# Exps and reciprocals of standard heads in another order, and a pair's rests as P6, P7, P4

**Trace summary.** How to read it: one execution, slowest core, us unless ns; L and a number is a source line. 1 busy time by engine, 2 the same in 40 slices (tenths; PEclk the granted TensorE clock), 3 DMA queues, 4 the chain that set the end, 5 groups by cost and what they waited for, 6 DMA issues and landing times.

```text
span 835.2 us, 13347 instructions
## 1 busy us (share of the span) xinstructions
PE 820.1 (98%) x4310; PEld 693.1 (83%) x4310; DVE 533.3 (64%) x1301; ACT 453.8 (54%) x1098; POOL 444.1 (53%) x321
## 2 busy tenths in 40 slices
PE   9999999999999999999999999999999999899997
PEld 7788888888888888888888888888888888787876
DVE  5976486934443494747574576776767776656674
ACT  4745364646354564646453666767676764545332
POOL 0187436361625455352712566777767776544365
PEclk9999999999999999999999999999999999999999
DMA  6365769866363628687679897878878788432011
GB/s 251 132 226 200 275 228 351 297 240 219 135 217 133 222 81 279 224 304 282 247 290 292 283 362 243 290 252 289 277 264 286 247 284 281 151 124 64 1 38 64
DMA packets 105827, 186.35 MB, mean 223 GB/s; under 512 B 8480, under 2 KB 50592, under 8 KB 105760
## 3 DMA queue, kind: packets, MB, share of 16 engines
q1 hardware_dynamic: 105760, 185.52, 63.7%
HBM read 114.71 MB, written 70.78 MB: 222 GB/s over the span
## 4 chain that ended last, share of the span: by engine, by line
PE 87%; DVE 6%; ACT 3%; POOL 3%; issue 2%; POOLq 0%; ACTq 0%; DVEq 0%
PE chain L1686 10%; PE chain L1688 10%; PE chain L1687 10%; PE extra L1686 8%; PE extra L1688 7%; PE extra L1687 7%; PE chain L1870 6%; PE chain L1835 5%; PE extra L1914 4%; PE extra L1920 4%; PE extra L1917 4%; PE extra L1847 3%; ACT probs L989 2%; PE extra L1884 2%; PE extra L1890 1%
## 5 line engine op out<-in xcount | busy, mean ns | idle before, releaser
L710 POOL TENSOR_TENSOR w_lo<-w_raw,w_hi 128x1024 fp32r<-128x1024 f32 x33 | 81.9, 2481 | 195.9 <-ACT w_hi L854 195.9
L989 ACT ACTIVATE probs<-probs,neg_max 128x128 f32<-128x128 f32 x256 | 99.4, 391 | 39.1 <-DVE neg_max L1402 38.9
L746 POOL TENSOR_TENSOR probs<-probs,prob_scale 128x512 f32<-128x512 f32 x64 | 66.6, 1040 | 84.5 <-DVE prob_scale L1413 83.1
L854 ACT ACTIVATE w_hi<-w_raw 128x1024 fp32r<-128x1024 f32 x59 | 62.4, 1059 | 70.6 <-PE extra L1688 59.2
L1686 PE MATMUL chain<-t_hi,w_hi 128*128 128x512 f32 x256 | 100.0, 391 | 0.0
L1688 PE MATMUL chain<-t_hi,w_lo 128*128 128x512 f32 x256 | 99.6, 389 | 0.0
L1687 PE MATMUL chain<-t_lo,w_hi 128*128 128x512 f32 x256 | 99.6, 389 | 0.0
L738 POOL TENSOR_TENSOR full_bias<-mask_bias,pos_bias 128x1024 f32<-128x1024 f32 x32 | 76.6, 2393 | 40.8 <-DVE neg_max L1402 20.6
L1686 PE MATMUL extra<-t_hi,w_hi 128*128 128x512 f32 x192 | 74.9, 390 | 0.0
L1687 PE MATMUL extra<-t_lo,w_hi 128*128 128x512 f32 x192 | 74.7, 389 | 0.0
L1688 PE MATMUL extra<-t_hi,w_lo 128*128 128x512 f32 x192 | 74.7, 389 | 0.0
(11 more groups left out here) (219 smaller groups left out, 2067.9 us busy)
## 6 DMA issues: line engine op xcount, KB each, us to landing
w_ring<-wo_scr SPq DMA_DIRECT2D x35, 512.0 KB, 5.8
kT<-k_scr SPq DMA_DIRECT2D x32, 512.0 KB, 4.0
qT<-q_scr SPq DMA_DIRECT2D x32, 512.0 KB, 5.5
v<-v_scr SPq DMA_DIRECT2D x32, 512.0 KB, 4.6
v_scr<-dve_out SPq DMA_DIRECT2D x48, 256.0 KB, 4.2
k_scr<-dve_out SPq DMA_DIRECT2D x48, 256.0 KB, 2.5
q_scr<-dve_out SPq DMA_DIRECT2D x48, 256.0 KB, 4.0
wo_scr<-t_sum SPq DMA_DIRECT2D x20, 512.0 KB, 3.4
```

Of the source, the lines that this page charges most:

```text
L710: pool.tensor_tensor(w_lo[i][:, :], w_from[i][:, :], w_hi[i][:, :].bitcast(F32), ALU.subtract).then_inc(w_lo_made[i], 1)
L989: ins = act.activation(probs[p][:, b, :], probs[p][:, b, :], ACT.Exp, bias=neg_max[:, p, b:b + 1], scale=-1.0, accum_out=sums[:, p, b:b + 1])
```

**Starting point.**

- time, median of 3 runs: 836.87 us (836.77 to 836.97)
- profiled execution: 836.98 us, span 835.2 us
- PE busy: 820.1 us, 98% of the span
- DVE busy: 533.3 us, 64%
- ACT busy: 453.8 us, 54%
- POOL busy: 444.1 us, 53%
- granted clock of TensorE, mean: 0.999 of full speed

**Task.**

```python
def ref(x, ctx):                       # x 8x128x512, ctx 8x128x512, H = 32 heads of 128
    z = layernorm(x)
    q, k, v = rmsnorm(z) * ln_w @ w_q.T, ctx @ w_k.T, ctx @ w_v.T
    score = softmax(where(mask, q @ k.T + position_bias, -inf))   # per batch and head, 128x128
    x = x + tanh(g_xattn) * (z + (score @ v) @ w_out.T)
    y = layernorm(x)
    return x + tanh(g_ffn) * (y @ W_base.T + b_base + top2_experts(y))   # 8 experts of rank 16
```

**Modification.** For heads by whole products, ScalarE takes the second half's exps of head h + 2 between the two copies of the transposed probabilities of head h + 1, where they stood at the end of the step; VectorE takes their reciprocals right behind the second half's bias and minimum, ahead of the adds at the end of the same step, where they stood at the start of the next step. For heads by seven products the order of these stays. On GpSimd the low parts ("rests") of a pair's sums are made as P6, P7, P4 in place of P6, P4, P7, and the waits on their counter follow. The helpers in_forms and last_in_forms give the same places as the expressions they replace for the turns used here.

```diff
+REST_STEPS = (S_P5, S_P6, S_P7, S_P4)
...
+def of_rest(count, i):
+
+    return len(REST_STEPS) * count + REST_STEPS.index(i) + 1
...
 (GpSimd)
                 if second:
-                    for i in (S_P4, S_P7):
+                    for i in REST_STEPS[2:]:
                         sum_lo(h - 1, i)
...
 (ScalarE, keep_b12)
-                    act.wait_ge(sum_lo_made, of_sum(count - 1, S_P7))
+                    act.wait_ge(sum_lo_made, of_rest(count - 1, S_P7))
...
 (ScalarE, each head)
                 first_half_rounded(h)
+                ahead = 0 < h and h + 2 < H
                 if h + 1 < H:
                     copy_probsT(h + 1, 0)
+                if ahead and not by_seven(h):
+                    exp_scores(h + 2, 1)
+                if h + 1 < H:
                     copy_probsT(h + 1, 1)
                 second_half_rounded(h)
-                if 0 < h and h + 2 < H:
+                if ahead and by_seven(h):
                     exp_scores(h + 2, 1)
...
 (VectorE, sum_p5; sum_p6, sum_p4 and TensorE's put_unit likewise)
-                    dve.wait_ge(sum_lo_made, of_sum(count - 1, S_P4))
+                    dve.wait_ge(sum_lo_made, of_rest(count - 1, S_P4))
...
 (VectorE, each head)
-                if 1 < h and h + 1 < H:
+
+                early = 1 if before and before[0][0] == "unit" else 0
+                if summed and h + 1 < H:
                     prob_scales(h + 1, 1)
-
-                early = 1 if before and before[0][0] == "unit" else 0
                 for item in before[:early]:
                     add_out(item)
...
                 first_half_rest(h)
                 if ahead:
                     negate_and_max(h + 2, 1)
+                    if not by_seven(h):
+                        prob_scales(h + 2, 1)
                 for item in behind:
                     add_out(item)
```

More of the change, by code:

```diff
@@ L103, in of_sum, with in_forms, last_in_forms @@
     return len(SUM_STEPS) * count + SUM_STEPS.index(i) + 1
+def of_rest(count, i):
+    return len(REST_STEPS) * count + REST_STEPS.index(i) + 1
 WORK = [item for n in range(len(TURNS)) for item in work_behind(n)]
 COUNT = {item: m for m, item in enumerate(WORK)}
+def in_forms(n):
+    return n % 2 == 0 if n < BY_SEVEN[0] else (n - BY_SEVEN[-1]) % 2 == 0
+def last_in_forms(which):
+    return max(n for n in range(BY_SEVEN[0]) if in_forms(n) == which)
 def done_with(n):
@@ L117, in form_table @@
     place, free = {}, {}
-    freed_at = {k: done_with(0) if k < 4 else done_with(1) if k in WO_PLACES else 0 for k in range(FORM_PLACES)}
+    freed_at = {k: done_with(last_in_forms(True)) if k < 4 else done_with(last_in_forms(False)) if k in WO_PLACES else 0
+                for k in range(FORM_PLACES)}
     for n in BY_SEVEN:
@@ L350, in piece_place @@
                 j = i - FIRST_OF[TURN_OF[i]]
-                if TURN_OF[i] % 2 == 0:
+                if in_forms(TURN_OF[i]):
                     return w_ring[j][:, 0, :].bitcast(F32R), w_ring[j][:, 1, :].bitcast(F32R)
@@ L360, in attn_place @@
             j = h - FIRST_OF[TURN_OF[h]]
-            both = forms if TURN_OF[h] % 2 == 0 else attn_std
+            both = forms if in_forms(TURN_OF[h]) else attn_std
             return both[:, 2 * j, :], both[:, 2 * j + 1, :]
@@ L538, in load_form @@
                 else:
-                    sp.wait_ge(out_projected, done_with(0))
+                    sp.wait_ge(out_projected, done_with(last_in_forms(True)))
                 if k == 0:
@@ L1016, in attn_rounded @@
                 if TURN_OF[h] == BY_SEVEN[-1] + 1:
-                    act.wait_ge(out_projected, done_with(1))
+                    act.wait_ge(out_projected, done_with(last_in_forms(False)))
                 elif TURN_OF[h] > 1:
@@ L1443, in sum_p6 @@
                 if count > 0:
-                    dve.wait_ge(sum_lo_made, of_sum(count - 1, S_P6))
+                    dve.wait_ge(sum_lo_made, of_rest(count - 1, S_P6))
                 dve.scalar_tensor_tensor(out=kept_s2[:, :], in0=attended[1][:, :], scalar=-1.0, in1=kept_s1[:, :],
@@ L1451, in sum_p4 @@
                 dve.wait_ge(sums_made, of_sum(count, S_P6))
-                dve.wait_ge(sum_lo_made, of_sum(count, S_P5))
+                dve.wait_ge(sum_lo_made, of_rest(count, S_P5))
                 dve.scalar_tensor_tensor(out=kept_s1[:, :], in0=kept_s2[:, :], scalar=-1.0, in1=attended[0][:, :],
@@ L1906, in put_unit @@
                 else:
-                    pe.wait_ge(sum_lo_made, of_sum(last_pair, i))
+                    pe.wait_ge(sum_lo_made, of_rest(last_pair, i))
                 todo = list(turn) if turn else []
```

**Estimate beforehand.** The prediction took TensorE to bound the kernel behind the projections; 9.8 us of new waits less 3.8 us of old ones and 1.0 us for kept_s gave +5.0 us, so 841.9 us, range 838.0 to 845.0 us.

**Effect.** New time over old: 1.0122, so slower.

The changed kernel takes 847.30 us (median of 5 runs, 844.99 to 848.94) beside 836.87 us (836.46 to 837.27): a ratio of 1.0122, 95% interval 1.0106 to 1.0138. It is slower, by 10.4 us where 5.0 were forecast, and above the forecast's upper end of 845.0 us. The profiled execution took 848.94 us (span 847.1 us), the slowest of the five, with a mean granted clock of 0.993.

What follows compares the result with a forecast made beforehand.

Steps and rivals of the forecast that it cites:

- TensorE is the bound, so time changes only where it waits: Behind the projections, TensorE busy 98% of the span: time changes only where it comes to wait or stops waiting.
- The waits at the start of heads 26 to 29 go: Four waits for an add into acc behind reciprocals, 4.8 us: about 3.8 us back, some 0.4 us stays.
- The forecast's other side: Adds at the end of heads 24 to 29 have more slack than read: about 832 us; faster had chance 0.14.
- The moved reciprocals hold up an add: End of heads 24 to 29: first add done 3.2 us after the copy's start; 5.4 + 4.4 = 9.8 us lost.
- The same sum in head 24: End of head 24, first item a whole tile or unit: copy's start plus 3.2 us, 1.1 us lost.
- the low part P7 ahead of P4 wins 1 us: On GpSimd: keep_b12 goes one product earlier, winning 1 us of the 1.5 us of waits for kept_s.
- The sum, 9.8 - 3.8 - 1.0: Whole kernel: 9.8 us of new waits, less 3.8 us of old waits and 1.0 us for kept_s, gives +5.0 us.

**Why the prediction was right in its sign and too small.**

The main cause of the measured 10.4 us is that VectorE takes the moved reciprocals ahead of the adds at the end of a step. Those adds free the banks that TensorE's next items need, and the reciprocals wait for exps that ScalarE can start only behind the first copy of transposed probabilities. With the reciprocals put behind the adds, and everything else of the change kept, the kernel took 831.75 us beside 836.88 us before, and 847.30 us with them ahead.

The step of the prediction that failed is its first, that time changes only where TensorE waits: it put nothing for the clock at which TensorE runs behind a wait. In the profiled execution the low clock cost about 5.1 us beside waits that grew by 6.0 us, where the forecast was +5.0 us in all.

- *TensorE is the bound, so time changes only where it waits.* Half right. In the heads its waits for adds went from 4.8 us to 11.6 us; but time was also lost while it was busy, at the low clock.
- *The waits at the start of heads 26 to 29 go, worth 3.8 us.* Right: they went from 4.8 us to 1.0 us in the kernel with the reciprocals behind the adds. In the profiled executions the heads of that kernel, from the first product with v to the last, took 297.2 us in place of 301.8 us: 4.6 us, which are these 3.8 us and 0.8 us of waits for a pair's sums (kept_s). The other 0.5 us of its 5.1 us under the time before are not explained; in the profiled executions it lies ahead of the heads. The forecast's other side, about 832 us if the adds had slack, agrees with that kernel in its number alone: the adds had no such slack; in that kernel they stand ahead of the reciprocals.
- *The moved reciprocals hold up an add until 3.2 us behind the start of ScalarE's copy of the first transposed half, 2.7 us lost in heads 26 and 29 and 1.1 us in heads 24, 25, 27 and 28.* Right in mechanism. The two long waits measured 2.5 us each and three of the short ones 0.9 to 1.0 us, all a little under the forecast. The six waits come to 9.9 us beside the 9.8 us forecast; that this is so close is luck, since these were over and head 24 was under. With heads 26 and 29 alone in the new order the kernel took 7.1 us more than with none, with heads 25, 27 and 28 alone 3.9 us more.
- *The same sum in head 24.* This term was mis-sized: 2.0 us were lost there, not 1.1. The small product behind the reciprocals took 1.19 us instead of 0.16, and ended with an addition of GpSimd that was under way. The forecast used a short duration (0.35 us for reciprocal and product) for all heads.
- *Heads 1 to 3 left out.* A wait of 0.7 us came up there, which the forecast did not have.
- *On GpSimd, the low part P7 ahead of P4 wins 1 us of TensorE's waits for a pair's sums.* The wait fell by 0.8 us in the trace; alone the change of order gave 836.30 beside 836.88 us, a ratio of 0.9992 (0.9983 to 1.0002), so in the time it is not clear of zero.
- *The sum, 9.8 - 3.8 - 1.0.* What it left out is the largest miss, the clock of TensorE, a term put at nothing without a reason. Behind each of the three longest waits of the profiled execution (1.95 to 2.5 us) the granted clock fell to 0.50 for some microseconds, and the rows put the loss at 5.1 us together. The waits alone give + 6.0 us in that execution (adds + 6.8, kept_s - 0.8); with the clock it is 11.1 us of the 12.0 us by which it was longer. That execution is the slowest; in the median one, 10.4 us longer, the mean clock was 0.995 beside 0.999 before, which is worth 0.004 x 845.5 = 3.4 us, an estimate good to about 0.8 us. The forecast took every wait at its own length; with 3.4 to 5.1 us for the clock its 841.9 us would have been 845.3 to 847.0 us. That the clock is a cost that comes with the long waits and only in part of the executions is borne out by two kernels: with heads 26 and 29 alone in the new order ten executions spread from 837.0 us (clock 0.999) to 841.0 us (clock 0.996), while with heads 25, 27 and 28 alone, waits of 0.9 us, they lay within 1.0 us at a mean clock of 0.999 to 1.000.

The Trainium skill describes the two levels in "TensorE: Matmul & The Clock Gate", Part 1 (the table of the two states): the engine runs at 2.4 GHz when it has been busy, and a pause can bring it back to 1.2 GHz. The trace agrees on the levels, 1.00 and 0.50 of full speed. It also shows the clock falling behind waits of 1.95 and 2.5 us in an engine that is otherwise 98% busy, and not falling behind the same 2.5 us in the profiled execution of the kernel with heads 26 and 29 alone in the new order; what decides between the two was not found here.

**What to carry to other kernels.**

Moving a small operation earlier on an in-order engine is only free if its input is there when it comes up: look up what it would wait for, and what stands behind it that the bounding engine needs. Here the same operation a few lines later, behind the adds, turned a loss of 10.4 us into a gain of 5.1 us. When a change puts waits of a few microseconds into an otherwise full TensorE, price in the low clock that may follow, and widen the upper end of the range for it.

**What the runs showed of the hardware.**

- Each of three low stretches in the heads cost about 1.7 us beyond the wait before it (granted clock 0.57 over 4 us, 0.66 over 5 us, 0.72 over 6 us); groups of eight matmuls of 128 columns went from 1.06 us to 1.75 and 1.91 us.
- The spread between executions can tell of it: with two waits of 2.5 us ten executions lay 4.0 us apart, and their times went by their mean clock (837.0 to 838.0 us at 0.999 or 1.000, 838.4 to 839.5 us at 0.997 or 0.998, 841.0 us at 0.996). Two kernels without a wait above 1 us in this stage spread by 0.7 us (four executions) and 1.0 us (ten). It need not be the clock: with the reciprocals ahead of the adds in heads 1, 2, 3 and 24 alone, executions with a mean clock of 1.000 took 833.9 to 836.9 us, and what varied there was not found.
- VectorE's product of two 128x4 operands took 0.16 us as a rule and up to 1.19 us when a GpSimd addition was running; the long one in head 24 ended within 0.01 us of the addition's end. The Trainium skill says in "SBUF — State Buffer", "Who interferes with whom", that a VectorE instruction with two SBUF inputs and a GpSimd instruction that reads SBUF contend, and that the ports they share are an exclusive lock. The trace agrees: both inputs of the product and both of the addition lie in SBUF, and the product took 1.19 us against 0.16 us, ending at 697.18 us where the addition ended at 697.17 us. In another kernel's execution the product started 0.38 us later beside the same addition, took 0.80 us and ended at 697.17 us.
